# Other vectors' weights loaded in parts between stage 1's stores, and a rewritten last attention unit

### Which function is being tuned?

```python
tp = (silu(cond) @ Wt + bt)[:, None, :]
shift_msa, scale_msa, gate_msa, shift_mlp, scale_mlp, gate_mlp = jnp.split(tp, 6, axis=-1)
h = layernorm(x, g1, be1) * (1.0 + scale_msa) + shift_msa
h = attention(h, Wqkv, bqkv, Wproj, bproj)          # 16 heads, softmax over 1024 keys
x = x + gate_msa * h
h = layernorm(x, g2, be2) * (1.0 + scale_mlp) + shift_mlp
h = gelu(h @ W1 + b1) @ W2 + b2                     # hidden size 2048
x = x + gate_mlp * h
...
# second layer: emb = quantised(cond) @ quantised(w_proj).T + b_proj
scale, shift = jnp.split(emb, 2, axis=-1)
return rmsnorm(x, rms_weight) * (1.0 + scale) + shift
```

### What was edited?

Stage 1's queue on SyncE loaded Wt's columns 3D to 6D (`wt[1]`, 512 rows by 1536, used by `pe_norm_rows` for the MLP's vectors) in one DMA and the gate columns 2D to 3D in another, both ahead of the first store. Now `wt[1]` comes in four parts, each put behind one of the first chunk's stores, and the gate columns come behind a store of the second chunk.

In the last unit's stretch:
- Key tiles 1 and 3 (the merged ones) of unit 62 are no longer added by GpSimd: eight products with ones put them straight in the denominators' bank, and ScalarE's exponentials of tiles 1 and 3 of the last unit wait for these products.
- The order string is new: 12 projection products follow the first three score tiles, and four left tiles (54 to 57) are projected in the last unit, where two were. Six, where eight were, follow behind it.
- The residual sums, the norm's moments, and ScalarE's square root stand earlier; a one-column Gelu is run behind the square root; VectorE and GpSimd have new orders. In the MLP's first chunk ScalarE runs `act_up_tile` ahead of each weight split, and one weight load fewer is issued in the tail.

The diff, cut (left out: where four small buffers are allocated, the declaration of `pe_merged`, the names of two functions that `dve_normalise_mlp` is split into, and blank lines):

```diff
@@ -60,8 +60,8 @@
     PROJ_LAG = PER_B + 1
-    LAST_ORDER = ("sssVVsJsJsJsJs" "sssVdVdsJsJsJsJs" "sssVdVdsJsJsJsJs" "sssVdVdDsJsJsJsJs"
-                  "JJJJJJJJVdVd")
+
+    LAST_ORDER = ("sss" + "J" * 12 + "sVVee" + "sJsJsJsJVdD" + "sJsJsJsJVd" * 6 + "J" * 8 + "Vd")
     LEFT = list(range(NU - 1 - PROJ_LAG, B * KT))
     HB = 2
     NPC = KM // HB
@@ -328,9 +330,13 @@
         SUMS = ([int(w) for w, before in POOL_STEPS if w.isdigit() and not before]
                 + [int(w) for w, before in POOL_STEPS if w.isdigit() and before])
+
+        MERGED = [to for _, to in PAIRS.values()]
+        LAST_SUMS = [kt for kt in SUMS if kt not in MERGED]
+
         def sums_done(u, kt):
-            return len(SUMS) * u + SUMS.index(kt) + 1
+            return len(SUMS) * u + (LAST_SUMS if u == NU - 2 else SUMS).index(kt) + 1
@@ -355,9 +361,10 @@
                              t["Wqkv"][k * P:(k + 1) * P, RAW:2 * RAW]).then_inc(a_wraw[k], 16)
             sp.dma_start(bv[:, :],
                          t["bqkv"][2 * D:3 * D].partition_broadcast(P)).then_inc(a_bv, 16)
-            sp.dma_start(wt[0][:, :, 2 * D:3 * D],
-                         wt_view[:, :, 2 * D:3 * D]).then_inc(a_wtg, 16)
-            sp.dma_start(wt[1][:, :, :], wt_view[:, :, 3 * D:6 * D]).then_inc(a_wt[1], 16)
+
+            def load_wt_part(k):
+                sp.dma_start(wt[1][:, k, :], wt_view[:, k, 3 * D:6 * D]).then_inc(a_wt[1], 16)
+
             for c in range(NC):
                 b, half = divmod(c, NCH)
                 if 0 < c < NC - 1:
@@ -372,6 +379,12 @@
                         qk_dram[b, :, j * P:(j + 1) * P, half * CH:(half + 1) * CH]
                         .rearrange("s p t -> p s t"),
                         qk_out[n % 3][:, :, :].bitcast(fp32)).then_inc(a_qk[n % 3], 16)
+
+                    if c == 0 and j in (3, 6):
+                        load_wt_part(j // 3 - 1)
+                    elif c == 1 and j == 2:
+                        sp.dma_start(wt[0][:, :, 2 * D:3 * D],
+                                     wt_view[:, :, 2 * D:3 * D]).then_inc(a_wtg, 16)
                     if c == NC - 2:
                         sp_early_load(sp, j)
                     if c == NC - 1 and j == 1:
@@ -387,6 +400,8 @@
                     sp.wait_ge(dve_evict1, c * 12 + 8 + i + 1)
                     sp.dma_start(v_dram[b, at:at + P, :],
                                  v_out[n % 3][:, :]).then_inc(a_v[n % 3], 16)
+                    if c == 0 and i in (0, 2):
+                        load_wt_part(2 + i // 2)
                     if c == NC - 1 and i == 1:
                         send_max(sp, 0)
@@ -513,7 +528,7 @@
                 pe.wait_ge(a_wt[(0, 2)[n]], 16)
                 bank = MM[2 + n]
             else:
-                pe.wait_ge(a_wt[1], 16)
+                pe.wait_ge(a_wt[1], 16 * KD)
                 if n:
                     pe.wait_ge(act_rows, 3)
                 else:
@@ -1160,10 +1175,10 @@
                 pe.wait_ge(dve_gated, u - PROJ_LAG + 1)
             elif u:
                 pe.wait_ge(dve_attn, u)
-            pe.wait_ge(pool_sum, len(SUMS) * (u + 1))
+            pe.wait_ge(pool_sum, sums_done(u, (LAST_SUMS if u == NU - 2 else SUMS)[-1]))
             for h in range(GH):
                 i = pe.matmul(psum[h * HD:(h + 1) * HD, DEN_BANK, :], ones[:, :],
-                              probs(u, KT - ROTATING)[:, h, :], start=True, stop=True)
+                              probs(u, KT - ROTATING)[:, h, :], start=u < NU - 2, stop=True)
             i.then_inc(pe_den, 1)
         def pe_project_product(pe, n, bank, m):
@@ -1255,7 +1270,9 @@
                     act.wait_ge(pool_sum, sums_done(u - 1, before))
             else:
                 act.wait_ge(pe_pv, KT * (u - 1) + kt + 1)
-                if kt % 2:
+                if kt % 2 and u == NU - 1:
+                    act.wait_ge(pe_merged, MERGED.index(kt) + 1)
+                elif kt % 2:
                     act.wait_ge(pool_sum, sums_done(u - 1, kt))
                 else:
                     act.wait_ge(a_pair["AB"[kt // 2]], 16 * u)
@@ -1282,6 +1299,8 @@
                         act_weigh(act, u - 1)
                     elif what == "a" and tile >= 0:
                         act_project(act, tile)
+                        if u == NU - 2:
+                            act_project(act, LEFT[0])
@@ -1411,6 +1430,8 @@
                     elif what == "l":
                         if u - PROJ_LAG >= 0:
                             pool_project(pool, u - PROJ_LAG)
+                        if u == NU - 2:
+                            pool_project(pool, LEFT[0])
                     else:
                         pool_add(pool, v, int(what))
@@ -1493,20 +1514,32 @@
                 load_weights(sp, m)
         def sp_tail(sp):
-            for tile in range(LEFT[0] - 1, LEFT[2]):
+            for tile in range(LEFT[0] - 1, LEFT[4]):
                 store_gated(sp, tile)
             sp.wait_ge(pe_den, NU)
             sp.wait_ge(act_weighted, NU)
-            sp.wait_ge(pe_proj2, LEFT[2])
+            sp.wait_ge(pe_proj2, LEFT[4])
             load_rows3(sp, 0)
             loaded = 3
-            for n, tile in enumerate(LEFT[2:], 2):
+            for n, tile in enumerate(LEFT[4:], 4):
                 store_gated(sp, tile)
-                if n in (4, 5, 7, 8, 9):
+                if n in (4, 5, 7, 9):
                     load_weights(sp, loaded)
                     loaded += 1
             return TAIL_SPLITS, loaded
+
+        def pe_merged_denominators(pe, n):
+
+            u = NU - 2
+            if n == 0:
+
+                pe.wait_ge(dve_gated, LEFT[0])
+            pe.wait_ge(a_pair["AB"[n]], 16 * (u + 1))
+            for h in range(GH):
+                i = pe.matmul(psum[h * HD:(h + 1) * HD, DEN_BANK, :], ones[:, :],
+                              probs(u, MERGED[n])[:, h, :], start=n == 0, stop=False)
+            i.then_inc(pe_merged, 1)
         def pe_last_denominators(pe, kt):
             if kt == 0:
@@ -1531,56 +1564,63 @@
                     else:
                         pe_values(pe, u - 1, values - PV_LAG + KT)
                     values += 1
+                elif what == "e":
+                    pe_merged_denominators(pe, merged)
+                    merged += 1
                 elif what == "D":
                     pe_denominators(pe, u - 1)
                 elif what == "d":
                     pe_last_denominators(pe, dens)
                     dens += 1
                 elif what == "J":
-                    if products == 0:
-                        pe.wait_ge(dve_smax, ALL_MAXIMA)
                     n, m = divmod(products, 3 * KD)
+                    if m == 0:
+                        pe_wait_left_bank(pe, n)
                     pe_project_product(pe, LEFT[n], left_bank(LEFT[n]), m)
                     products += 1
-            for n, tile in enumerate(LEFT[2:], 2):
-                if n == 2:
-                    pe.wait_ge(dve_attn, NU - 1)
-                else:
-                    pe.wait_ge(dve_gated, tile - 2)
+            for n, tile in enumerate(LEFT[4:], 4):
+                pe_wait_left_bank(pe, n)
                 pe_project(pe, tile, left_bank(tile))
-                if n in (7, 8):
-                    pe_transpose_h(pe, 0, (2 * n - 14, 2 * n - 13))
+                if n in (5, 7):
+                    pe_transpose_h(pe, 0, (n - 5, n - 4))
+
+        def pe_wait_left_bank(pe, n):
+            if n < 2:
+                pe.wait_ge(dve_smax, ALL_MAXIMA)
+            elif n == 2:
+                pe.wait_ge(dve_attn, NU - 1)
+            else:
+                pe.wait_ge(dve_gated, LEFT[n - 3] + 1)
         def act_tail(act):
             u = NU - 1
-            act_project(act, LEFT[0])
             scores, values = 0, 0
             for what in LAST_ORDER:
                 if what == "s":
                     act_exponential(act, u, *divmod(scores, GH))
                     scores += 1
-                    if scores == 16:
-                        act_project(act, LEFT[1])
+                    if scores in (3, 14, 24, 32):
+                        act_project(act, LEFT[1 + (3, 14, 24, 32).index(scores)])
                 elif what == "V":
                     values += 1
                     if values == PV_LAG:
                         act_weigh(act, u - 1)
-            act_project(act, LEFT[2])
-            act_project(act, LEFT[3])
+            act_project(act, LEFT[5])
+            act_sqrt_mlp(act, 0)
+
+            act.wait_ge(act_sqrt2, 1)
+            act.activation(gelu_probe[:, :], inv_std2[:, 0:1], ACT.Gelu)
             act_weigh(act, u)
-            for n in (4, 5):
-                act_project(act, LEFT[n])
-            act_sqrt_mlp(act, 0)
             act.wait_ge(pe_den, NU)
             act.wait_ge(dve_gated, LEFT[2])
             act_weights(act, 0)
+            act_weights(act, 1)
             act_project(act, LEFT[6])
-            act_weights(act, 1)
```

(72 more changed lines are left out.)

### What did one profiled run look like?

One profiled execution on the slowest core, in us unless ns is written; L12 is line 12 of the kernel. 1 busy time (PEld: TensorE's weight loads), 2 busy tenths in 40 slices (PEclk: granted clock), 3 DMA queues, 4 the chain that ended last, 5 costly groups with the idle time before them and its releaser, 6 DMA issues.

```text
span 3887.8 us, 50174 instructions
## 1 busy us (share of the span) xinstructions
PE 3839.0 (99%) x18691; PEld 2645.9 (68%) x18691; DVE 2410.2 (62%) x4029; ACT 1807.3 (46%) x3228; POOL 2021.7 (52%) x685
## 2 busy tenths in 40 slices
PE   8999999999999999999999999999999999999998
PEld 6887875445555555555555555788888888888887
DVE  5566558888888888888888884244333334334443
ACT  3222224666666666666666665333333333333333
POOL 1000004899999999999999997422222223222221
PEclk9999999999999999999999999999999999999999
DMA  6544466667676766776667674211111211111110
GB/s 231 195 180 163 184 212 149 143 145 165 141 158 153 164 144 153 155 163 145 152 155 164 142 155 120 79 36 44 38 47 40 64 49 36 44 36 44 36 44 22
DMA packets 203663, 455.74 MB, mean 117 GB/s; under 512 B 16485, under 2 KB 55461, under 8 KB 187293
## 3 DMA queue, kind: packets, MB, share of 16 engines
q1 hardware_dynamic: 185276, 320.41, 28.8%
q0 software_dynamic: 18144, 132.13, 16.5%
HBM read 201.77 MB, written 117.54 MB: 82 GB/s over the span
## 4 chain that ended last, share of the span: by engine, by line
PE 91%; POOL 5%; DVE 1%; DMA 1%; issue 1%; ACT 1%; SPq 0%; POOLq 0%; ACTq 0%; DVEq 0%
PE psum L1138 13%; PE psum L1152 11%; PE psum L613 11%; PE psum L492 10%; PE psum L493 10%; PE psum L494 10%; PE psum L1757 6%; PE psum L1759 6%; PE psum L1761 6%; POOL probs_round L1390 4%; PE psum L1179 4%; PE psum L1165 1%; DMA qk_parts<-qk_out 1%; PE psum L1710 1%; PE psum L546 1%
## 5 line engine op out<-in xcount | busy, mean ns | idle before, releaser
L958 DVE TENSOR_REDUCE max_part<-psum 128x1 f32<-128x512 f32 x2048 | 1277.3, 681 | 215.2 <-PE psum L613 213.2
L1390 POOL TENSOR_TENSOR probs_round<-probs_round,probs_round 128x2048 f32<-128x2048 f32 x189 | 889.2, 4705 | 32.5 <-PE psum L1152 27.4
L1921 DVE TENSOR_TENSOR g_parts<-g_full,g_parts 128x512 fp32r<-128x512 f32 x256 | 265.9, 1039 | 822.2 <-ACT g_parts L1815 822.2
L1138 PE MATMUL psum<-q_stack,k_stack 98*128 98x512 f32 x2048 | 751.4, 417 | 9.4 <-ACT probs L1270 9.3
L613 PE MATMUL psum<-k_stack,q_stack 96*128 96x512 f32 x2048 | 753.7, 407 | 3.6 <-DVE max_part L958 1.4
L1270 ACT ACTIVATE probs_round<-psum 128x512 f32<-128x512 f32 x1024 | 554.2, 604 | 416.7 <-PE psum L1138 416.6
L1270 ACT ACTIVATE probs<-psum 128x512 f32<-128x512 f32 x1024 | 541.9, 601 | 149.9 <-POOL probs_round L1390 84.2
L1138 PEld LDWEIGHTS psum<-q_stack,k_stack 98*128 98x128 f32 x2048 | 376.7, 189 | 343.2 <-ACT probs L1270 147.2
L1390 POOL TENSOR_TENSOR probs_round<-probs_round,probs 128x2048 f32<-128x2048 f32 x126 | 578.0, 4587 | 9.8
L1811 ACT ACTIVATE g_full<-psum,cols 128x512 f32<-128x512 f32 x256 | 176.6, 690 | 820.1 <-PE psum L494 819.7
L2016 POOL TENSOR_TENSOR y_out<-y_out,rows 128x512 f32<-128x512 f32 x60 | 77.4, 1290 | 879.2 <-DVE y_out L1956 879.2
(11 more groups left out here) (183 smaller groups left out, 4989.0 us busy)
## 6 DMA issues: line engine op xcount, KB each, us to landing
probs<-probs POOLq DMA_DIRECT2D x126, 1024.0 KB, 7.9
qk_parts<-qk_out SPq DMA_DIRECT2D x128, 512.0 KB, 3.1
k_stack<-qk_parts SPq DMA_DIRECT2D x96, 512.0 KB, 6.9
q_stack<-qk_parts SPq DMA_DIRECT2D x192, 256.0 KB, 7.3
x_in<-in_x SPq DMA_DIRECT2D x16, 1024.0 KB, 5.4
v_rows<-v_out SPq DMA_DIRECT2D x64, 256.0 KB, 2.0
v_group<-v_rows SPq DMA_DIRECT2D x32, 512.0 KB, 11.7
gated_attention<-gated SPq DMA_DIRECT2D x64, 256.0 KB, 4.8
```

What stands on the lines that cost most here:

```text
L958: dve.reduce_max(max_part[:, n:n + 1], psum[:, SMAX[at.turn % 3], :], AX.X).then_inc(dve_smax, 1)
L1138: pe.matmul(psum[:, ST[n % 3], :], k_stack[G % 2][0:ROWS, h, kt * P:(kt + 1) * P], q_stack[u % 3][0:ROWS, h, :], start=True, stop=True).th ...
L1390: pool.tensor_tensor(total[:, :, :], total[:, :, :], probs(u, kt)[:, :, :], ALU.add).then_inc(pool_sum, 1)
```

### What were the times without the change?

| what | us |
|---|---|
| time, median of 3 executions | 3888.92 |
| lowest and highest | 3887.3, 3889.24 |
| the profiled execution: its time | 3890.7 |
| its span in the profile | 3887.8 |
| TensorE (PE) busy | 3839.0 |
| VectorE (DVE) busy | 2410.2 |
| GpSimd (POOL) busy | 2021.7 |
| ScalarE (ACT) busy | 1807.3 |
| mean granted TensorE clock | 0.997 |
| one addition of a key tile by GpSimd (L1390), mean of 189 | 4.705 |

### What happened to the run time?

Change in run time: -0.36%.

The changed kernel takes 3874.62 us (median of 6, 3873.71 to 3875.52), the kernel before 3888.72 us beside it. That is 14.1 us less, a ratio of 0.9964 with a 95% interval of 0.9952 to 0.9977. The profiled span fell from 3887.8 to 3872.4 us, by 15.4 us. TensorE is busy 3834.3 us where it was 3839.0, although eight products were added: there is less time at the lower clock, in which one product of the MLP took 0.43 us in the chain of waits and not 0.23.

What follows compares the result with a forecast made beforehand. TensorE, busy 3839.0 of 3887.8 us, sets the end; only idle time and low-clock stretches can be won. 5.0 + 8.1 + 3.3 + 7.0 - 1.7 = 21.7 us, about 4 us kept back, gives 3871 us, range 3865 to 3879.

Steps and rivals of the forecast that it cites:

- Last unit: Between 2360 and 2380 us: TensorE's idle 4.7 us and clock shortfall 3.4 us go, 8.1 us; eight products cost 1.7 us.
- stalls behind GpSimd's residual sums: Last unit: late sums hold two left tiles' low parts, TensorE stalls twice, clock drops; about 3893 us, chance of slower 0.01.
- MLP's start: First MLP tiles: the 4.4 us wait for the Gelu and 2.6 us of lowered clock go, 7.0 us.
- Stage 1: Around 36 to 60 us: weight load in parts frees the first query store; 3.3 us idle, 1.7 us clock, about 5.0 us.
- Tail: Projection behind the last unit: waits for VectorE and GpSimd's low parts, 2.4 us each, go; at most 3.3 us counted.
- the reserve: About 4 us kept back from the sum, for short waits for GpSimd's low parts as six tiles follow the last unit.

### Why was the prediction right and where it missed?

The forecast was 3871 us between 3865 and 3879, faster; measured were 3874.62 us against 3888.72 us. The main cause is shown: TensorE sets the time of this kernel, and the change removed waits of it together with the lower clock behind them. Two of these places carry most of it. In the last attention unit ScalarE, and through it TensorE, no longer waits for GpSimd to add two key tiles: with only these two tiles sent through products with ones in the kernel before, the time fell from 3888.3 to 3881.94 us. At the MLP's start the first Gelu no longer stands behind the split of a late weight: with only that order changed in the kernel before, it fell from 3889.61 to 3880.62 us.

- **Last unit: right.** The step said that GpSimd's additions of 4.7 us hold ScalarE and through it TensorE, and that dropping two is worth 8.1 us less 1.7 us for eight products with ones, 6.4 us. That part made alone won 6.4 us, with an interval from 2.7 to 10.1 us, and in the traces of the kernels before and after the stretch is 6.2 us shorter for the same work. The projection products at the unit's start were named as part of the cure, but were not needed for it: without them TensorE was as busy, 20.00 of 20 us. What was feared for this unit, stalls behind GpSimd's residual sums, did not come: TensorE waited for no low part there.
- **MLP's start: right.** The step forecast 7.0 us for the first Gelu, held up behind a late weight load and a table load; the traces give 6.7 us, and the order changed alone won 9.0 us by the medians, 4.7 to 12.1 us by the interval. The weight load was the cause. With the order alone changed, the table load of 1.28 us stayed in its place, behind it ScalarE still waited 2.26 us for the weight, and TensorE had no wait.
- **Stage 1: the mechanism right, the size not confirmed.** The step gave 5.0 us, 3.3 us of waiting and 1.7 us of lowered clock. In three traces with the old loads the wait was 3.3, 2.1 and 2.5 us, and in one of them the clock did not fall; with the new loads it was gone in all five, and the attention's first weighted sum comes 3.4 us earlier in the mean of the traces. Timed alone, the loads won 1.7 us, with an interval from 5.4 us less to 1.9 us more. How much of the 14.1 us is theirs stays open within that.
- **Tail: wrong, and this is the step that failed.** It forecast that at most 3.3 us of waits behind the last unit go, and kept back 4 us over all for short waits for GpSimd's low parts. The old waits went, but the stretch lost 2.8 us. Nothing waited for the low parts in the changed kernel. TensorE stood 4.46 us ahead of the transposes of the MLP's first chunk, and the clock between 2400 and 2410 us fell to 0.69. The step put nothing against VectorE's four normalisations, which these transposes read. In the kernel before they were done 7.7 us ahead of the transposes. In the changed kernel TensorE comes to the transposes 14.3 us sooner, counted from VectorE's first step on the last unit's denominators, since four left tiles fewer and no waits stand ahead of them; the normalisations end only 2.2 us sooner. They start 5.2 us sooner, but take 6.97 us where they took 3.98, as three of the four, and not one, now stand beside work of GpSimd. With the splits put later and nothing else changed they took 1.91 us, the wait was gone, and the kernel took 3870.97 us; with the transposes one tile later instead it took 3870.36 us.

Both of these kernels are within 1 us of the forecast of 3871 us, though each has 2.4 or 2.8 us of waits for low parts in place of the stall. By timing alone the intervals of the two and of the changed kernel still overlap, and it is the traces that show the wait gone. In the traces the tail came out 2.1 us worse than the forecast with its reserve (2.8 us lost against 3.3 less 4 us). The rest of the 3.6 us missed is not settled; the wins in stage 1 are the least certain. That the total still fell well inside the range is in part luck: the reserve was kept for waits that did not come, and covered most of one that nobody had named.

The mechanism of the slow normalisations is told by the rows. The three slow ones took 2.63, 1.48 and 2.56 us beside GpSimd instructions of 2.40, 1.44 and 2.52 us, and each ended within 0.3 us of its neighbour's end; one with no such neighbour takes 0.54 us, the median of all 64. So each waited its neighbour out. The Trainium skill, page "SBUF — State Buffer", section "Who interferes with whom", states that GpSimd shares a pair of memory ports with VectorE, that some VectorE operations, `tensor_scalar` among them, can take this pair as well, and that whoever issues first holds it for the whole instruction, while the other blocks fully. The trace agrees with that rule: 2.63 us beside a split, 0.54 us without.

### What carries over to other kernels?

Where one engine is busy 99% of the span, list its few waits, and charge each with the clock shortfall of the windows behind it; in two of three places the traces then gave that sum within half a microsecond. Take the size of a single wait from more than one trace where there is one, as the same wait measured 2.1 and 3.3 us. When side work is packed more tightly around a critical stretch, look not only at when each piece starts, but at which engine works beside it: a normalisation that cost 0.54 us elsewhere cost up to 2.63 us beside GpSimd's splits. The trace of the kernel before had the warning: one of the same four took 2.61 us beside a split there, and no one waited for it.

### What did the runs show of the hardware?

The same wait did not always lower the clock. With the old loads, TensorE's waits of 2.5 and 3.3 us in stage 1 were followed by a mean clock of 0.93 in that window, the one of 2.1 us by 1.00. And when GpSimd's splits were put later, the slowdown moved on: the two VectorE subtractions behind the normalisations, 1.81 us together in the changed kernel, took 5.67 us beside two splits of 5.21 us together, here without a wait of TensorE for them.

```profile
2404.12 5.67 DVE L1968 TENSOR_TENSOR h_lo<-work,h_hi 128x512 fp32r<-128x512 f32 x2
...
2404.03 5.21 POOL L1476 TENSOR_TENSOR w_lo<-w_raw,w_hi 128x1024 fp32r<-128x1024 f32 x2
```
